# Splitting and turning the next tile's embeddings in other places of the block loop (CIN tower, one core)

**Profiler page.** One profiled execution on the slowest core, in us unless ns is written; L12 is line 12 of the kernel. 1 busy time (PEld: TensorE's weight loads), 2 busy tenths in 40 slices (PEclk: granted clock), 3 DMA queues, 4 the chain that ended last, 5 costly groups with the idle time before them and its releaser, 6 DMA issues.

```text
span 311.0 us, 3789 instructions
## 1 busy us (share of the span) xinstructions
PE 248.8 (80%) x1338; PEld 195.2 (63%) x1338; DVE 210.5 (68%) x311; ACT 182.9 (59%) x239; POOL 121.6 (39%) x104
## 2 busy tenths in 40 slices
PE   2458988344877777679959799995979999999997
PEld 0122433132666565567848588784858878899995
DVE  1878999547987946697793768779394877843100
ACT  3342662426668746686693658769473876848303
POOL 5777777778888878888700000000000000000000
PEclk9995999865779959599995999999789999999999
DMA  3797001000111120112101010110101011010000
GB/s 65 195 341 232 6 6 10 6 7 5 24 27 11 19 26 8 17 13 26 21 8 21 2 16 4 23 15 5 23 0 21 1 23 17 7 21 0 2 0 2
DMA packets 26742, 9.93 MB, mean 32 GB/s; under 512 B 21794, under 2 KB 25784, under 8 KB 26595
## 3 DMA queue, kind: packets, MB, share of 16 engines
q1 hardware_dynamic: 23523, 8.86, 12.2%
q0 software_dynamic: 3200, 0.83, 3.2%
HBM read 7.11 MB, written 0.00 MB: 23 GB/s over the span
## 4 chain that ended last, share of the span: by engine, by line
PE 40%; DVE 26%; ACT 19%; issue 12%; DMA 1%; SPq 1%; ACTq 0%; DVEq 0%
DVE gram_sb L910 10%; DVE prod L808 10%; PE sel_ps L454 9%; ACT gram_sb L602 7%; ACT xs L602 5%; PE sel_ps L377 5%; PE sel_ps L394 3%; PE gram_ps L498 3%; PE t_ps L433 3%; PE x_ps L454 3%; ACT prod_hi L602 3%; PE gram_ps L447 2%; PE x_ps L419 2%; DVE prod_lo L805 2%; PE x_ps L421 2%
## 5 line engine op out<-in xcount | busy, mean ns | idle before, releaser
L361 POOL DMA_INDIRECT emb<-tbl_dram,ids_sb x100 | 121.4, 1214 | 32.8 <-issue 29.9
L602 ACT ACTIVATE prod_hi<-prod 128x1536 fp32r<-128x1536 f32 x32 | 47.7, 1490 | 31.6 <-DVE prod L808 31.6
L805 DVE TENSOR_TENSOR prod_lo<-prod,prod_hi 128x1536 fp32r<-128x1536 f32 x32 | 56.0, 1753 | 1.3
L602 ACT ACTIVATE gram_sb<-gram_ps 128x640 f32<-128x640 f32 (+1 forms) x39 | 45.9, 1176 | 6.6 <-PE gram_ps L498 5.2
L808 DVE TENSOR_TENSOR prod<-xs 128x1024 f32<-128x1024 f32 (+1 forms) x32 | 29.2, 955 | 20.8 <-ACT xs L602 20.8
L498 PE MATMUL gram_ps<-gram_sb 125*64 125x512 bf16 x120 | 32.3, 418 | 12.6 <-DVE gram_sb L910 7.3
L419 PE MATMUL x_ps<-prod_hi,w_hi 128*128 128x512 f32 x96 | 40.2, 419 | 0.0
L420 PE MATMUL x_ps<-prod_lo,w_hi 128*128 128x512 f32 x96 | 39.2, 408 | 0.0
L421 PE MATMUL x_ps<-prod_hi,w_lo 128*128 128x512 f32 x96 | 38.9, 405 | 0.0
L910 DVE TENSOR_SCALAR gram_sb<-gram_sb,rows_sb 125x512 bf16<-125x512 f16 x120 | 37.3, 386 | 1.3 <-PE gram_ps L498 1.3
L498 PEld LDWEIGHTS gram_ps<-gram_sb 125*64 125x64 bf16 x120 | 13.0, 117 | 28.6 <-DVE gram_sb L910 8.0
(11 more groups left out here) (110 smaller groups left out, 369.0 us busy)
## 6 DMA issues: line engine op xcount, KB each, us to landing
w_sb<-w_dram SPq DMA_DIRECT2D x1, 2496.0 KB, 13.8
e_diag<-e_rows SPq DMA_DIRECT2D x128, 19.5 KB
emb<-tbl_dram,ids_sb POOLq DMA_INDIRECT x100, 2.8
wt_sb<-wt_dram SPq DMA_DIRECT2D x2, 512.0 KB, 6.4
wt_sb<-tbl_dram SPq DMA_DIRECT2D x10, 62.5 KB
prod<-w0a_dram SPq DMA_DIRECT2D x1, 448.0 KB
prod<-w0b_dram SPq DMA_DIRECT2D x1, 448.0 KB
wt_sb<-tbl_dram SPq DMA_DIRECT2D x4, 78.1 KB
```

The costliest lines, as they stand in the source:

```text
L361: pool.indirect_dma_start(emb[:, t % 2, f * D:(f + 1) * D], None, tables[f], bass.IndirectOffsetOnAxis(ap=ids_sb[:, column:column + 1], ax ...
L602: return nc.scalar.activation(o, i, ACT.Copy)
L805: return nc.vector.tensor_tensor(o, whole, hi, ALU.subtract)
```

**Old kernel.**

| what | value |
|---|---|
| median of 3 runs | 311.36 us (311.06 to 314.57) |
| the profiled execution's own time | 312.85 us |
| its span in the trace | 311.0 us, mean granted TensorE clock 0.912 |
| TensorE matmul busy | 248.8 us, 80% |
| VectorE busy | 210.5 us, 68% |
| ScalarE busy | 182.9 us, 59% |

**Computes.**

```python
e = jnp.stack([tbl_f[ids[:, f]] for f in range(39)], axis=1)      # 512 x 39 x 16
x, outs = e, []
for W in (W0, W1):                                                # 128 outputs each
    inter = (x[:, :, None, :] * e[:, None, :, :]).reshape(B, -1, 16)
    x = jnp.einsum('bid,hi->bhd', inter, W)
    outs.append(x.sum(axis=-1))
h = jnp.concatenate(outs + [dense_ctx], axis=1)
h = jnp.maximum(h @ W_top1 + b_top1, 0.0)
h = jnp.maximum(h @ W_top2 + b_top2, 0.0)
y = h @ W_top3
```

**Modification.** The split for tile t+1 moves from the end of the steps with s % 4 = 2 to the end of the steps with s % 4 = 1, on ScalarE and on VectorE; on VectorE it stands ahead of that step's `take_z`. The turn stays where it was in TensorE's order, but goes in four quarters of four transposes, one PSUM bank each, in the order second buffer's banks 0 and 1, then the first buffer's banks 1 and 0; each quarter signals by itself. ScalarE copies quarters 0 and 2, VectorE 1 and 3. The first quarter waits for the previous block's products from the second buffer, the last for those from the first buffer.

```diff
--- before.py
+++ after.py
@@ -200,6 +200,7 @@
         h1_late_ps, h2_late_ps = sel_ps[0][:, 0, :], sel_ps[0][:, 1, 0:M2]
         y_ps = sel_ps[1][0:1, 0, :]
 
+        quarters_ps = [sel_ps[i][0:SPLIT, a, :] for i, a in ((1, 0), (1, 1), (0, 1), (0, 0))]
         spread_ps = sel_ps[0]
         values_ps = gram_ps
         turned_ps = [x[:, 0:TILES * 2 * D].rearrange("p (t c) -> p t c", c=2 * D) for x in (x1_ps, t_ps)]
@@ -292,6 +293,11 @@
             x = emb[:, t % 2, f0 * D:f1 * D] if p < LOOKED else emb_hot[:, t, :]
             return x.rearrange("p (f d) -> p f d", d=D)
 
+        def turned_quarter(q):
+
+            return (embT[0:SPLIT, :, 4 * q:4 * q + 4].rearrange("p b d -> p d b"),
+                    quarters_ps[q].rearrange("p (d b) -> p d b", d=4))
+
         def bursts_to(s):
 
             return BURST_SLOTS.index(s) + 1
@@ -370,19 +376,20 @@
 
             def turn_emb(t):
                 pe.wait_ge(emb_lo_done, len(PARTS) * (t + 1))
-                for half in range(2):
-                    if t > 0 and half == 0:
+                for q in range(4):
+                    if t > 0 and q == 0:
+                        pe.wait_ge(mult_done[1], COLS * t)
+                    if t > 0 and q == 3:
                         pe.wait_ge(left_mult_done, COLS * t)
-                    for q in range(8):
-                        mm = nc.tensor.transpose(
-                            sel_ps[half][0:SPLIT, q // 4, q % 4 * P:(q % 4 + 1) * P],
-                            emb_split[:, :, 8 * half + q], ident_sb[:, :])
+                    for i in range(4):
+                        mm = nc.tensor.transpose(quarters_ps[q][:, i * P:(i + 1) * P], emb_split[:, :, 4 * q + i],
+                                                 ident_sb[:, :])
                     mm.then_inc(emb_turned, 1)
 
             def select(c, i):
 
                 if c % COLS == 0:
-                    pe.wait_ge(embT_done, 2 * (c // COLS + 1))
+                    pe.wait_ge(embT_done, 4 * (c // COLS + 1))
                 elif i == 0:
                     pe.wait_ge(left_mult_done, c)
                 else:
@@ -606,7 +613,7 @@
 
             def split_emb(t):
                 if t > 0:
-                    act.wait_ge(emb_turned, 2 * t)
+                    act.wait_ge(emb_turned, 4 * t)
                 for p, (f0, f1) in enumerate(PARTS):
                     if p < LOOKED:
                         act.wait_ge(looked_up[p], 16 * (f1 - f0) * (t + 1))
@@ -615,9 +622,9 @@
                     copy(emb_split[:, f0:f1, :].bitcast(F32R), emb_part(t, p)).then_inc(emb_hi_done, 1)
 
             def take_embT(t):
-                act.wait_ge(emb_turned, 2 * t + 1)
-                copy(embT[0:SPLIT, :, 0:8].rearrange("p b d -> p d b"),
-                     sel_ps[0][0:SPLIT, :, :].rearrange("p a (d b) -> p (a d) b", d=4)).then_inc(embT_done, 1)
+                for q in (0, 2):
+                    act.wait_ge(emb_turned, 4 * t + q + 1)
+                    copy(*turned_quarter(q)).then_inc(embT_done, 1)
 
             def take_fields(c):
                 act.wait_ge(sel_done[0], c + 1)
@@ -774,8 +781,9 @@
                     take_gram(s - 1, 1)
                 if more:
                     take_emb_rows(s + 1)
+                if s % COLS == COLS - 3 and s + 3 < N:
+                    split_emb(s // COLS + 1)
                 if s % COLS == COLS - 2 and s + 2 < N:
-                    split_emb(s // COLS + 1)
                     take_embT(s // COLS + 1)
             take_x1T(N - 1)
             take_h1(0)
@@ -814,10 +822,9 @@
                              emb_split[:, f0:f1, :]).then_inc(emb_lo_done, 1)
 
             def take_embT(t):
-                dve.wait_ge(emb_turned, 2 * t + 2)
-                nc.vector.tensor_copy(embT[0:SPLIT, :, 8:16].rearrange("p b d -> p d b"),
-                                      sel_ps[1][0:SPLIT, :, :].rearrange("p a (d b) -> p (a d) b", d=4),
-                                      ).then_inc(embT_done, 1)
+                for q in (1, 3):
+                    dve.wait_ge(emb_turned, 4 * t + q + 1)
+                    nc.vector.tensor_copy(*turned_quarter(q)).then_inc(embT_done, 1)
 
             def spread(x, n):
                 return x.unsqueeze(1).to_broadcast([P, n, 512])
```

**Predicted.** TensorE was taken to set the pace at tile boundaries. Gains of 5.9, 5.4, 4.7 and 0.9 us make 16.9; less 2.0 for the moved split, net 14.9; less 2 for small waits: 298.5 us, range 295 to 303.

**Outcome.** Faster: a run takes 4.3% less time than it did.

The changed kernel took 298.59 us in the median of 4 runs (298.57 to 299.52), the kernel before 312.97 us beside it (311.06 to 316.58): a ratio of 0.957, with a 95% interval of 0.949 to 0.9645. In a second comparison the changed kernel took 300.63 us in the median of 6 runs (299.55 to 303.84), a ratio of 0.961 (0.956 to 0.966).

A forecast was written before the change was run, and what follows sets the result against it.

The forecast's parts named there:

- TensorE set the pace at the boundary: Tile boundary: TensorE runs out of work, waits 3.52 us for the split, turns in 3.63 us, then transposes x1 and does main.
- the idle time was paid twice: Tile boundary: besides the 3.52 us wait, the turn behind it runs at clock 0.50, against 1.00 just before the wait.
- The size of the turn: Second boundary: at full clock the turn takes about 1.8 us, half of 3.63, and hides ahead of the e_rows copy's end.
- 5.9, 5.4 and 4.7 us less: Select starts earlier: 5.9 us at the second boundary, about 5.4 at the first, about 4.7 at the third, already at full clock.
- The price of the moved split: Select waits for z copies behind the earlier split: 0.9 us lost at steps 5 and 9, perhaps 0.2 at step 1, 2.0 total.
- The 0.2 us forecast for step 1: Step 1, where the split also moves: perhaps 0.2 us lost, part of the 2.0 us price.
- 0.9 us at the start from the quarters: Start of the kernel: the pipelined copies of the first turn give some 0.9 us.
- The 2 us taken off for small new waits: Whole kernel: an allowance of 2 us taken off the net gain of 14.9 us for small new waits.
- The way to a slower kernel: Three boundaries: split's 1.3 us on the path, select still waiting for something late, about 315 us; slower by over 2%: 0.02.

**Why the prediction was right.**

The main cause: at each of the three tile boundaries inside the loop, TensorE ran out of work and waited 3.5 us for the split of the next tile's embeddings, and then did the turn at about half clock (granted 0.50, 0.50 and 0.56). With the split done a step earlier the turn starts at once, at full clock, and hides ahead of ScalarE's copy to `e_rows`, for which TensorE has to wait anyway before it transposes x1 into the same PSUM buffer. The boundary intervals from select to select fell from 18.33, 19.02 and 17.58 to 13.26, 13.24 and 13.24 us, 15.2 us together; the span fell by 14.2 us, and the time from 312.97 to 298.59 us, against a prediction of 298.5 us (from 311.36).

- **That TensorE set the pace at the boundary** held. With the split moved alone, turn and copies left in halves, the boundaries were 13.29, 13.24 and 13.25 us; with the turn and its copies in quarters but the split left late they stayed at 17.6 to 18.6 us and the time did not move (ratio 0.999, 0.994 to 1.003).
- **That the idle time was paid twice, the second time in clock,** held. The prediction read this from a stretch at clock 1.00, a wait of 3.52 us, and a turn at 0.50. With that wait merely filled by throwaway matmuls, the split left late, the turn took 1.97 us in place of 3.63 at the second boundary, the boundaries fell by 1.57, 2.81 and 1.36 us, and the kernel took 305.82 us. So of the 15.2 us at least 5.7 go with the clock alone (the sum of the three; at the first boundary the throwaway matmuls ran 0.6 us past the split), and at most 9.5 with the idle time and with hiding the turn. The Trainium skill's page "TensorE: Matmul & The Clock Gate", section "HAM oscillation — how this bites in real kernels", describes a kernel in which TensorE waits for transfers between its bursts of matmuls and begins each burst at the lower clock; the trace agrees, with a granted clock of 0.50 in the turn before the change and 1.00 after it.
- **The size of the turn, about 1.8 us at full clock, hidden ahead of the e_rows copy,** held: 1.91 us, with 0.64 us of waiting left behind it. With the turn forced behind that copy, the boundaries grew by 1.70, 2.98 and 3.40 us.
- **5.9, 5.4 and 4.7 us less at the second, first and third boundary** came out as 5.78, 5.07 and 4.34: the x1 transposes and main took 2.54 us for the 2.52 forecast.
- **The price of the moved split** was over-sized, 2.0 us in all: 0.9 us was forecast in each of the steps 5 and 9, where the z copies queue behind the split, and 0.58 and 0.55 us were measured. The split itself ended 1.74 us after the e_rows copy began, as the sum had it (150.26 to 152.0), but the z copies ended 0.33 us behind it and not 0.6. With the z copies put ahead of the split the two intervals went back to 11.77 and 11.73 us, which shows the queue on VectorE as the cause. The 0.2 us forecast for step 1 is not shown: the interval there (block 2 to 3) was 11.61 us after and 11.34 before, but the select waits for nothing of the split's, and a second trace of the changed kernel has 11.32.
- **0.9 us at the start from the quarters** held in the traces: where the first turn took 3.61 us, the first select came 5.56 us after its start with the split moved alone and 4.71 us with the quarters too, 0.85 us less. In whole times nothing shows: 300.63 us for the whole change and 300.45 us for the split alone, side by side.
- **The 2 us taken off for small new waits** were not there as such. The measured terms (15.2 less at the boundaries, 0.7 from the first turn to the first select, 1.1 more in the steps 5 and 9) make 14.8, and the span fell by 14.2; the rest is 1.0 us more from the select of block 0 to that of 1, of 2 to 3 and of 5 to 6, against a first turn that began 0.5 us earlier. A drop of the clock behind the second boundary (interval 13.31 us, 11.67 before) was matched by one that was gone behind the third (11.68, 13.31 before). Which boundary gets that drop differs from execution to execution.
- **That the time came within 0.1 us is luck.** The forecast was a fall of 12.9 us from 311.36 us; measured was one of 14.4 from 312.97 us, so a fall that was 1.5 us larger met a starting time that was 1.6 us higher. In a second comparison the changed kernel took 300.63 us.
- **The way to a slower kernel,** the split's whole 1.3 us on the path while the select still waits for something late, did not come: the copies of embT ended 0.66 us ahead of the select, which waited for TensorE's own work. With three of main's nine matmuls moved behind the select the boundaries fell to 12.65 us and the select followed the last copy by 0.06 us, so little is left before the copies set it.

Three further edits to the changed kernel (the z copies ahead of the split, main parted around the select, eight throwaway matmuls in the idle time of the steps 3, 7 and 11) gave 293.89 us together, a ratio of 0.936 (0.931 to 0.942) to the kernel before.

**What to carry to other kernels.**

When a wait of TensorE ends in a slow stretch of its own, price both: the wait and the half clock behind it (here up to 9.5 us, with what the turn gained by hiding, and at least 5.7 us of 15.2). Move the producer of what it waits for into a gap of an earlier step, and look at what queues behind it there: the order of two short jobs on VectorE was worth 0.6 us a step. Overlapping copies with their producer gains nothing while the consumer's own engine is busy until after they end.

**What was not expected of the hardware.**

- The same idle time drops the clock or not. With the turn put behind the e_rows copy, 2.32 us of idle time left the first turn at clock 1.00 (1.94 us), while 2.31 and 2.35 us ahead of the second and third brought them to 0.58 and 0.53 (3.22 and 3.45 us). With 18 throwaway matmuls ahead of the very first turn (4.35 us at clock 1.00), 2.02 us of idle time were left and the turn ran at 0.50. What tells these cases apart stays open.
- Adding matmuls to TensorE made the kernel before 2% faster (0.981, 0.974 to 0.987), with nothing moved.
- An extra 1.6 us (13.3 in place of 11.7 us, at a mean granted clock of 0.87 in place of 1.00) stands behind the second boundary, the third or both, and not always at the same one in two traces of the same kernel. Of the 20 intervals in the ten traces with TensorE idle for 1.6 to 2.3 us in that step, 14 show it; of the 6 in the three traces in which throwaway matmuls filled that idle time, none does.
